# Long convolution: image norms taken at the end of the deformable layer, and the forward transform of the next image run during the output of this one

### What does this kernel compute?

```python
def _gn(v, G=32, eps=1e-5):
    B_, C_, H_, W_ = v.shape
    g = v.reshape(B_, G, C_ // G, H_, W_)
    m = jnp.mean(g, axis=(2, 3, 4), keepdims=True)
    s = jnp.var(g, axis=(2, 3, 4), keepdims=True)
    return ((g - m) / jnp.sqrt(s + eps)).reshape(v.shape)

# x: (8, 64, 128, 128)
x = x + _L0_conv_ref(_gn(x), ...)      # spectral encoder
x = x + _L1_conv_ref(_gn(x), ...)      # shifted maxima
x = x + _L2_conv_ref(_gn(x), ...)      # deformable convolution
x = x + _L3_conv_ref(_gn(x), ...)      # long convolution:
#   k_f = rfftn(k, s=(256, 256)) / 256**2      (one kernel per channel, not per image)
#   u_f = rfftn(input, s=(256, 256))
#   out = irfftn(u_f * k_f)[..., :128, :128] + input * bias
```

### Which lines change?

At the end of the deformable layer, VectorE takes statistics of each piece after its residual sum, and keeps mean and variance of each image's channels in `kept`. The loading pass over the images in `image_norms` is gone: one small chain for all 8 images makes the factors from `kept`, turns them and stores 4 rows per image to HBM. The Toeplitz weights are loaded in four parts at the start of `convolve_images`, and the product waits for them part by part. The forward transform of image 0 runs by itself while they load; that of image b+1 runs inside the output part of image b, tile after tile, with its loads issued from ScalarE's queue (the first two tiles from SyncE's). The input tiles have two buffers instead of four. The output part has two buffers, `ci_outs`, in which the residual is loaded, scaled, summed in place, and from which it is stored; a load into one waits for the store from it to land. The diff, cut to its core:

```diff
+
+            def statistics(k):
+                for i in range(k, k + 2):
+                    dve.wait_ge(s["added"], i + 1)
+                    last = nc.vector.bn_stats(st["raw"][:, i, :], out(i).rearrange("p r w -> p (r w)"))
+                if k == 14:
+                    last.then_inc(s["chain"], 1)
             dve.sem_inc(g["own"], 1)
...
+                if k >= 4:
+                    statistics(k - 4)
             sum_pieces(14)
+            statistics(12)
+            statistics(14)
+            dve.wait_ge(s["chain"], 12)
+            link(dve, s["chain"], 13, nc.vector.bn_aggr(st["mv"][:], st["raw"][:].rearrange("p k s -> p (k s)")))
+            nc.vector.tensor_copy(t.kept[:, bass.ds(t.b, 1), :].rearrange("p b k -> p (b k)"), st["mv"][:])
     clear(nc, [s["chain"], s["act"], s["added"], s["restored"]] + list(g.values()))
 
 
...
-def long_conv(nc, a, scratch):
+def long_conv(nc, a, scratch, kept):
+    norm_rows = nc.dram_tensor("norm_rows", (B, 4, C), F32, kind="Internal").ap()
+    image_norms(nc, a, kept, norm_rows)
+    convolve_images(nc, a, scratch, norm_rows)
 
...
-def image_norms(nc, a, scratch, norms, toep, toep_in):
+def image_norms(nc, a, kept, norm_rows):
...
+            def _(pe):
+                pe.wait_ge(consts, 48)
+                nc.tensor.matmul(pm[:, 0:B], pair[:], kept[:, :, 0], start=True, stop=True).then_inc(mean_done, 1)
+                pe.wait_ge(chain, 3)
+                nc.tensor.matmul(pm[:, B:2 * B], pair[:], dev[:, :, 1], start=True, stop=True).then_inc(var_done, 1)
+                pe.wait_ge(chain, 13)
+                nc.tensor.transpose(pm[0:4 * B, 64:64 + C], rows[0:C].rearrange("p b k -> p (b k)"), ident[:]).then_inc(turn_done, 1)
...
+        def both(sp, out, in_, signal):
+            for g in range(2):
+                sp.dma_start(out[64 * g:64 * g + 64], in_[64 * g:64 * g + 64]).then_inc(signal, 16)
+
+        def load_rows(sp, b, k, signal):
+            sp.dma_start(nb[:, k:k + 2, :].rearrange("p k c -> p (k c)"),
+                         norm_rows[:, k:k + 2, :].rearrange("b k c -> b (k c)")[bass.ds(b, 1), :].broadcast_to([P, 2 * C])).then_inc(signal, 16)
+
+        def load_x(eng, b, q):
+            eng.dma_start(tiles[:, q % 2], src[b][:, 4 * q:4 * q + 4, :]).then_inc(x_in[q % 2], 16)
+
+        def normalise(dve, q):
+            dve.wait_ge(x_in[q % 2], 16 * (q // 2 + 1))
+            if q == 0:
+                dve.wait_ge(norms_in, 16)
+            nc.vector.tensor_tensor(tiles[:, q % 2], tiles[:, q % 2], row(0, q), ALU.subtract).then_inc(s["centred"], 1)
+            dve.wait_ge(s["centred"], q + 1)
+            nc.vector.tensor_tensor(tiles[:, q % 2], tiles[:, q % 2], row(1, q), ALU.mult).then_inc(s["scaled"], 1)
+
+        def forward(pe, q):
+            pe.wait_ge(s["scaled"], q + 1)
+            for g in range(2 * q, 2 * q + 2):
+                if g >= 2:
+                    pe.wait_ge(s["rows_copied"], g - 1)
+                for j in range(2):
+                    last = nc.tensor.matmul(p1[:, g % 2, 256 * j:256 * j + 256], tiles[:, q % 2, 2 * (g % 2) + j, :], fwd[:], start=True, stop=True)
+                last.then_inc(s["rows_done"], 1)
+
+        def copy_rows(act, b, q):
+
+            for g in range(2 * q, 2 * q + 2):
+                act.wait_ge(s["rows_done"], g + 1)
+                if g % 2 == 1 and q + 2 < NQ:
+                    load_x(act, b, q + 2)
+                for j in range(2):
+                    last = nc.scalar.copy(spec[:, :, :, 2 * g + j], p1[:, g % 2, 256 * j:256 * j + 256].rearrange("p (s f) -> p s f", s=2))
+                last.then_inc(s["rows_copied"], 1)
         with nc.Block() as block:
             @block.sync
             def _(sp):
+                ...
-                sp.wait_ge(toep_in, 16)
-        with nc.Fori(0, B) as b:
+                for k in range(4):
+                    part = toep[:].rearrange("p (s f) w -> p s f w", s=2)[:, :, 32 * k:32 * k + 32, :]
+                    rows = hankel(scratch["ktable"]).rearrange("p (s f) w -> p s f w", s=2)[:, :, 32 * k:32 * k + 32, :]
...
+            def _(act):
+                load_x(act, 0, 0)
+                load_x(act, 0, 1)
+                for q in range(NQ):
+                    copy_rows(act, 0, q)
+
+            @block.vector
+            def _(dve):
+                for q in range(NQ):
+                    normalise(dve, q)
+
+            @block.tensor
+            def _(pe):
+                pe.wait_ge(fwd_in, 16)
+                for q in range(NQ):
+                    forward(pe, q)
+        used = [norms_in, factors_in] + list(s.values()) + x_in + raw_in + stored
+        clear(nc, used)
+
+        def convolve(b, nxt):
             with nc.Block() as block:
                 @block.sync
...
+                    load_rows(sp, b, 2, factors_in)
+                    if nxt is not None:
+                        load_rows(sp, nxt, 0, norms_in)
+                        load_x(sp, nxt, 0)
+                        load_x(sp, nxt, 1)
                     for q in range(NQ + 1):
                         if q < NQ:
                             if q >= 2:
-                                sp.wait_ge(s["out_set"], q - 1)
-                            both(tiles[:, q % 2], src[b][:, 4 * q:4 * q + 4, :], raw_in[q % 2])
+                                sp.wait_ge(stored[q % 2], 32 * (q // 2))
+                            both(sp, outs[:, q % 2], src[b][:, 4 * q:4 * q + 4, :], raw_in[q % 2])
                         if q >= 1:
                             sp.wait_ge(s["out_set"], q)
-                            both(dst[b][:, 4 * q - 4:4 * q, :], tiles[:, 2 + (q - 1) % 2], stored[(q - 1) % 2])
+                            both(sp, dst[b][:, 4 * q - 4:4 * q, :], outs[:, (q - 1) % 2], stored[(q - 1) % 2])
                     for k in range(2):
                         sp.wait_ge(stored[k], 32 * NQ // 2)
 
...
                 @block.gpsimd
                 def _(pool):
-                    pool.wait_ge(s["factor_set"], 1)
-                    row = lambda k, q: nb[:, k, 4 * q:4 * q + 4].rearrange("p (c a) -> p c a", a=1).broadcast_to([P, 4, W])
+                    pool.wait_ge(factors_in, 16)
                     for q in range(NQ):
                         pool.wait_ge(raw_in[q % 2], 32 * (q // 2 + 1))
-                        nc.gpsimd.tensor_tensor(tiles[:, q % 2], tiles[:, q % 2], row(2, q), ALU.mult).then_inc(s["base_mult"], 1)
+                        nc.gpsimd.tensor_tensor(outs[:, q % 2], outs[:, q % 2], row(2, q), ALU.mult).then_inc(s["base_mult"], 1)
                         pool.wait_ge(s["base_mult"], q + 1)
-                        nc.gpsimd.tensor_tensor(tiles[:, q % 2], tiles[:, q % 2], row(3, q), ALU.add).then_inc(s["based"], 1)
+                        nc.gpsimd.tensor_tensor(outs[:, q % 2], outs[:, q % 2], row(3, q), ALU.add).then_inc(s["based"], 1)
 
...
+                        if nxt is not None and g in (4, 8):
+                            normalise(dve, g // 4 - 1)
 
                     def output(q):
                         dve.wait_ge(s["back_done"], q + 1)
                         dve.wait_ge(s["based"], q + 1)
-                        if q >= 2:
-                            dve.wait_ge(stored[q % 2], 32 * (q // 2))
-                        nc.vector.tensor_tensor(tiles[:, 2 + q % 2], p4[:, q % 2, :].rearrange("p (c w) -> p c w", c=4)[:, :, ::-1], tiles[:, q % 2], ALU.add).then_inc(s["out_set"], 1)
+                        o = outs[:, q % 2]
+                        nc.vector.tensor_tensor(o, p4[:, q % 2, :].rearrange("p (c w) -> p c w", c=4)[:, :, ::-1], o, ALU.add).then_inc(s["out_set"], 1)
                     for q in range(NQ):
                         dve.wait_ge(s["turn_done"], q + 1)
                         if q >= 1:
                         if q >= 1:
                             output(q - 1)
+                        if nxt is not None and 2 <= q + 1 < NQ:
+                            normalise(dve, q + 1)
 
                 @block.scalar
                 def _(act):
...
                         nc.scalar.copy(turned[:, 0, :], p2[:, q % 2, 0, :]).then_inc(s["turn_copied"], 1)
+                        if nxt is not None and q >= 1:
+                            copy_rows(act, nxt, q - 1)
+                    if nxt is not None:
+                        copy_rows(act, nxt, NQ - 1)
 
                 @block.tensor
...
                     for g in range(NG):
+                        if g % 8 == 0:
+                            pe.wait_ge(toep_in[g // 8], 32)
                         if g >= 2:
...
-        clear(nc, [consts, toep_in])
+                        if nxt is not None:
+                            forward(pe, q)
+            clear(nc, used)
+        with nc.Fori(0, B - 1) as b:
+            convolve(b, (b + 1) % B)
+        convolve(B - 1, None)
+        clear(nc, [consts, fwd_in] + toep_in)
 
```

(155 more changed lines are left out.)

### What did one profiled run look like?

One profiled execution on the slowest core, in us unless ns is written; L12 is line 12 of the kernel. 1 busy time (PEld: TensorE's weight loads), 2 busy tenths in 40 slices (PEclk: granted clock), 3 DMA queues, 4 the chain that ended last, 5 costly groups with the idle time before them and its releaser, 6 DMA issues. The chain is left out here.

```text
span 10795.2 us, 103424 instructions
## 1 busy us (share of the span) xinstructions
PE 7780.2 (72%) x34407; PEld 4082.4 (38%) x34408; DVE 6770.7 (63%) x9253; ACT 2181.5 (20%) x3180; POOL 4772.3 (44%) x2911
## 2 busy tenths in 40 slices
PE   5777578787656776597948759394879893287887
PEld 5666355555222322232312213131223231166666
DVE  3878312121778887787958769395879795533333
ACT  2444233232101000011101111110111111123232
POOL 0000457674011111187957759395779793021212
PEclk8666578788888888798969879696989896699999
DMA  5334543442332222201001010200110104722222
GB/s 99 63 63 78 158 111 90 110 104 71 74 67 52 57 57 60 63 17 32 1 25 32 16 41 1 56 1 25 32 32 1 32 1 102 140 71 70 75 66 76
DMA packets 643576, 625.65 MB, mean 58 GB/s; under 512 B 129946, under 2 KB 524357, under 8 KB 638104
## 3 DMA queue, kind: packets, MB, share of 16 engines
q1 hardware_dynamic: 603852, 568.06, 23.6%
q0 software_dynamic: 37408, 43.07, 1.6%
q10 hardware_dynamic: 1928, 9.47, 0.3%
HBM read 459.25 MB, written 161.12 MB: 57 GB/s over the span
## 5 line engine op out<-in xcount | busy, mean ns | idle before, releaser
L1677 POOL TENSOR_TENSOR df_work<-df_work 128x1024 f32<-128x1024 f32 (+1 forms) x1280 | 3094.7, 2418 | 704.8 <-DVE df_work L1736 529.7
L1736 DVE TENSOR_TENSOR df_work<-df_pmix,df_x 128x1024 f32<-128x1024 f32 (+1 forms) x1664 | 1891.6, 1173 | 162.3 <-PE df_pmix L1602 151.8
L1602 PE MATMUL df_pmix<-df_work,df_mix 32*128 32x512 f32 x6400 | 1504.9, 671 | 120.7 <-DVE df_work L1736 112.0
L1576 PE MATMUL df_pa<-df_x,df_field_taps 128*114 128x512 f32 x2304 | 1163.1, 625 | 194.7 <-PEq L43 93.1
L1233 POOL TENSOR_TENSOR sm_prod<-sm_prod,sm_raws 128x512 f32<-128x512 f32 x128 | 222.7, 1740 | 1526.1 <-DVE sm_prod L1225 1526.1
L1602 PEld LDWEIGHTS df_pmix<-df_work,df_mix 32*128 32x128 f32 x6400 | 440.7, 190 | 1117.0 <-DVE df_work L1736 787.8
L2366 POOL TENSOR_TENSOR ci_tiles<-ci_tiles,ci_nb 128x512 f32<-128x512 f32 x128 | 133.9, 1046 | 1495.3 <-DMA ci_tiles<-map_x 1495.3
L1590 PE MATMUL df_pspread<-df_fields,df_spread 115*128 115x512 f32 x1536 | 770.9, 640 | 0.0
L1576 PEld LDWEIGHTS df_pa<-df_x,df_field_taps 128*114 128x114 f32 x2304 | 367.1, 179 | 934.4 <-issue 880.6
L1167 PE MATMUL sm_conv<-sm_x,sm_w 128*128 128x512 f32 x1280 | 601.1, 616 | 135.7 <-DVE sm_prod L1225 109.4
L1647 ACT COPY df_work<-df_pspread 128x512 f32<-128x512 f32 x256 | 150.0, 586 | 2520.8 <-PE df_pspread L1590 2520.8
(11 more groups left out here) (472 smaller groups left out, 12680.7 us busy)
## 6 DMA issues: line engine op xcount, KB each, us to landing
ci_tiles<-map_x SPq DMA_DIRECT2D x512, 128.0 KB, 2.7
row_gathered<-arg_x SPq DMA_DIRECT2D x80, 512.0 KB, 11.2
df_x<-map_x SPq DMA_DIRECT2D x18, 2112.0 KB, 21.9
fm_x<-arg_x SPq DMA_DIRECT2D x18, 2080.0 KB, 21.6
in_x<-map_x SPq DMA_DIRECT2D x18, 2048.0 KB, 21.5
sm_x<-map_x SPq DMA_DIRECT2D x16, 2080.0 KB, 21.0
fu_x<-arg_x SPq DMA_DIRECT2D x16, 2048.0 KB
fu_work<-arg_x SPq DMA_DIRECT2D x256, 128.0 KB
```

Of the source, the lines that this page charges most:

```text
L1576: last = nc.tensor.matmul(t.pa[0:FIELDS, :], t.field_taps[:, tap, :], x[:, 1 + 4 * k + ky:5 + 4 * k + ky, 1 + kx:1 + kx + W], start=(tap = ...
L1602: last = nc.tensor.matmul(t.pmix[:, (STEPS * k + j) % 2, i, :], t.mix[part][row:row + STRIP, e, :], t.coefs[row:row + STRIP, part, :], sta ...
L1677: nc.gpsimd.tensor_tensor(acc, acc, product(k, j), ALU.add).then_inc(s["pool_added"], 1)
L1736: nc.vector.tensor_tensor(out, src, shifted(k, row, col, distance, len(which)), ALU.mult).then_inc(s["mix_read"], 1)
```

### How fast was the old version?

| | before |
|---|---|
| median time of 3 runs | 10797.75 us (10788.62 to 10804.32) |
| the profiled execution | 10796.98 us, span 10795.2 us |
| TensorE busy over the span | 7780.2 us (72%) |
| VectorE busy | 6770.7 us (63%) |
| GpSimd busy | 4772.3 us (44%) |
| ScalarE busy | 2181.5 us (20%) |
| GELU of the deformable layer's end, ScalarE, per image (16 pieces) | 11.4 us |
| statistics pass over 8 images, VectorE, 128 elements each (512) | 99.8 us, 279 ns each |
| forward transform of image 0, first copy on ScalarE to the end of the last | 38 us (9385.09 to 9423.14 us) |
| norm of a tile, VectorE: subtract, scale | 692 and 685 ns |
| residual of a tile, GpSimd: multiply, add | 1046 and 1045 ns |
| sum of an output tile, VectorE | 690 ns |
| issue of one load or store of a half tile on SyncE | 0.65 us |
| load of a half tile (128 KB), issue to landing | 2.7 us |
| 40 us of output alone (9510 to 9550 us): TensorE, VectorE, GpSimd busy | 24.72, 11.69, 20.02 us |
| 40 us of output alone: granted TensorE clock, share of full speed | 0.92 |

### What was expected?

It took VectorE to bound the deformable layer's end and the turn of two in-place buffers to pace the convolution's output. The sum 10797 - 212 + 92 - 58 gave about 10620 us, range 10530 to 10710 us.

### Did it help?

The kernel now needs 2.7% less time.

| | before | after |
|---|---|---|
| median of 4 runs each | 10800.33 us | 10511.8 us (10506.93 to 10515.5) |
| ratio to before | | 0.9734, 95% interval 0.9717 to 0.9751 |
| span of the profiled execution | 10795.2 us | 10513.7 us |

What follows compares the result with a forecast made beforehand.

Steps and rivals of the forecast that it cites:

- third term: Convolution's period: forward goes under the output, which slows to 11 us per two tiles; 165 us an image, 58 us less.
- The prediction's rival: Convolution's output: ScalarE-queue loads, in-place buffers, VectorE's order add up; 8.2 us a tile, period 208, about 10960 us; slower: 0.05.
- First term: Kernel table's store to first product: separate norm pass goes, small chain and 16.8 MB load beside forward stay; 212 us less.
- Second term: Deformable layer's end: 16 added statistics passes of 0.68 us per image on VectorE's path, with aggregation about 92 us more.

### Why was the prediction wrong?

The prediction had the direction and the three terms; it was 108 us too slow (10620 against 10511.8 us), outside its range. The failed step is the third term, the convolution's period: it accounts for 68 of the 108 us. The first two terms add 19 and 17 us in the same direction; a miss of their size alone would have stayed inside the range. The rest is rounding.

**The causes of the gain.** There are two, of like size. The separate pass for the norms went away: with that alone the kernel took 10663 us instead of 10792 us, a net 129 us. The pipelined convolution brought the rest: 147 us by the spans of that kernel and of the full change. Inside the second part the forward transform under the output is the mechanism: with everything else of the change in place and the forward moved behind the output, the period of an image rose from 157.3 to 192.9 us and the kernel took 10771 us. The prediction's rival, in which loads, buffers and VectorE's order add up to 8.2 us a tile, did not come about: a tile took 5.6 us on average.

**First term, forecast 212 us less: 231 us less.** From the kernel table's store to the first product it took 338.2 us before and takes 107.2 us now; the prediction had 120 us for the latter. Its small chain measured 14.5 us to the first load instead of 25 us. The 16.8 MB load and the forward beside it, forecast as 95 us, took 93 us; with the load ahead of the forward, as only the norms were changed, this stretch was 19 us longer. The rest of the gap, 6 us, is the start of the first product before, which seven periods put at 9417 us and the trace has at 9423 us.

**Second term, forecast 92 us more: 75 us more.** The path was right, VectorE has no idle time before these passes. The size was taken from the duration of one pass, 0.68 us. In a row the passes start closer together, as VectorE's timeline after the change shows:

```profile
9107.54 2.46 DVE L1993 BATCH_NORM_STATS2 dfo_raw<-df_out 128x6 f32<-128x512 f32 x4
9110.03 0.59 DVE L2012 BATCH_NORM_AGGREGATE dfo_mv<-dfo_raw 128x2 f32<-128x96 f32 x1
```

Four passes end after 2.46 us, 0.6 us each. The Trainium skill ("Perfetto Trace Analysis", section "Optimizing Scalar/DVE Operations") gives each VectorE instruction on SBUF an access overhead of about 60 ns, and says that the profile shows about twice this, as the write-acknowledgement half overlaps with the next instruction. These rows agree in kind and size: a pass lasts 0.68 us by itself, and the next starts 0.6 us after it, an overlap of some 0.08 us. GpSimd's first piece of image 0 and last piece of image 7 at the deformable layer's end, before (first row) and after, give the price over seven images (ns, then first and last start):

```profile
L1978 POOL TENSOR_SCALAR df_x<-df_x,df_scale_in x64: 762/778/822, 5051.7 to 9015.4; 128x512 f32<-128x512 f32 x64
L1978 POOL TENSOR_SCALAR df_x<-df_x,df_scale_in x64: 758/768/771, 5050.4 to 9085.9; 128x512 f32<-128x512 f32 x64
```

3963.7 us became 4035.5 us: 10.3 us an image and not 11.5 us. The eighth paid only 5.0 us (from that last piece to the table's store, 69.6 us before and 74.6 us after). That its last passes ran while the layer's last stores landed is likely: the next stage's first load is issued 3.9 us after the end of the last store's issue before the change and 3.6 us after it. No run took this apart.

**Third term, forecast 58 us less: 126 us less. This is the step that failed.** The mechanism, the turn of an in-place buffer, was right in the main; the size of the period was not. The prediction charged eight images 165 us each, 1320 us: 88 us for 16 output tiles, 59 us for the product, 18 us for head, tail and end of block. Seven images took 157.3 us and the last, which has no forward beside its output, 145.0 us: 1246 us. (The same stretch before the change was 1372 us, not 1378 us.) In the seven images 84.0 us on average lie between the first and the last sum, 15 steps of 5.6 us and not 16 of 5.5 us, and 73.3 us outside. In the last image it is 73.3 us, 15 steps of 4.9 us, and 71.7 us. So per image some 4 us were too much in the tiles and 4 us in the rest, where the 18 us had no row behind them; in the last image it was 15 and 5 us.

That 5.5 us a tile met the 5.6 us beside the forward was luck in part. The prediction summed one turn of an in-place buffer to 9.6 us for two tiles and added 1.4 us for wake-ups, a term that no row shows. In the last image a turn took 9.9 us on average, so 0.3 us of the 1.4 were there. In the seven others it took 11.2 us, but with the forward moved behind the output 10.2 us, so that most of the allowance was filled by a cost which the prediction did not name. One turn of image 0, in the timeline after the change:

```profile
9362.07 0.69 DVE L2436 TENSOR_TENSOR ci_outs<-ci_p,ci_outs 128x512 f32<-128x512 f32 x1 [1.78 <-POOL ci_outs L2415]
...
9363.35 1.39 SPq L2317 DMA_DIRECT2D out<-ci_outs  x2
...
9366.88 1.46 SPq L2317 DMA_DIRECT2D ci_outs<-map_x  x2
...
9370.82 1.04 POOL L2413 TENSOR_TENSOR ci_outs<-ci_outs,ci_nb 128x512 f32<-128x512 f32 x1 [3.30 <-DMA ci_outs<-map_x]
...
9373.08 0.69 DVE L2436 TENSOR_TENSOR ci_outs<-ci_p,ci_outs 128x512 f32<-128x512 f32 x1 [2.84 <-POOL ci_outs L2415]
```

The cost lies in the two transfers of the turn. On average over the seven images it is 3.8 us from the store's issue to the load's issue, and 3.4 us with the forward moved behind; from there to GpSimd it is 4.0 and 3.6 us. That is 0.8 of the 1.0 us.

**The mechanism of the pace.** The prediction said that one turn of an in-place buffer (store, load, GpSimd, sum) gives the pace. The sums bear it out: of the time that VectorE sat idle before them, nearly all was ended by GpSimd's second operation (busy us, mean ns, idle before):

```profile
L2436 DVE TENSOR_TENSOR ci_outs<-ci_p,ci_outs 128x512 f32<-128x512 f32 x128 | 88.2, 689 | 294.2 <-POOL ci_outs L2415 292.1 <-PE ci_p L2501 2.1
```

Without GpSimd's two operations, 2.1 us of the turn, the last image went from 4.9 to 4.5 us a tile, not to 3.8 us. The turn is right for the change as it stands, but SyncE's own loop, landing of the store just issued plus three issues, is a second limit 0.4 us below it. What the two buffers cost can be read from the kernel with the forward moved behind the output: 77.2 us from the first to the last sum of image 0, where the kernel with only the norms changed, which has separate buffers for residual and sum, had 60.5 us.

**The queue.** That the tiles' loads are issued from ScalarE's queue matters little: with these loads on SyncE's queue the period rose by 2.9 us and the kernel took 10536 us. The Trainium skill ("DMA: Bandwidth & Descriptors", section "Issuing engines are not separate DMA queues") says that transfers run on the same 16 DMA engines whichever engine starts them, and that several issuers only save the issuing time. That run agrees: the 14 issues moved took 0.46 us each on SyncE, 6.4 us an image, and the period rose by less.

**Left open.** Why store and load land later beside the forward was not tried by itself. The tiles' loads, 3.7 MB an image on the same DMA engines, are the likely cause. VectorE's order and TensorE (73 us busy of the 87 us from the first to the last sum of image 0) explain little of it: from GpSimd's start to the sum it is 2.4 us beside the forward and 2.3 us with the forward moved behind the output.

### What carries over to other kernels?

A pass that only reloads data for statistics can be priced by the stretch that it holds, not by its busy time: here 99.8 us of VectorE work held over 200 us of the span (338.2 us from the kernel table's store to the first product with it, 126.3 us without), and moving it to where the data already lay cost 75 us. Work that is moved under another stage should be charged with the pace of that stage measured between its steps, n tiles having n - 1 of them, and every image that lacks the added work should be counted by itself. When buffers are merged to make room, look for in-order waits on the issuing queue: where it waits for the store that it has just issued, every tile pays a landing, here 4.5 us a tile with the three issues behind it, in the last image without GpSimd's operations, although there are two buffers.

### What did the runs show of the hardware that was not expected?

While the Toeplitz weights load, the DMA engines are full, at 290 GB/s, and the tile loads from the other queue land in 6.5 us instead of the 3.4 us that they take in the output part of image 0. The DMA issues after the change, 9160 to 9270 us (KB each, median us from issue to landing):

```profile
lc_toep<-kernel_rows SPq DMA_DIRECT2D x8, 2048.0 KB, 21.5
ci_tiles<-map_x ACTq DMA_DIRECT2D x16, 256.0 KB, 6.5
```

and the busy time by stretch there (us, busy of TensorE, weight load, VectorE, ScalarE, GpSimd, granted clock, DMA share, GB/s):

```profile
9180.00:9200.00 20.00, 11.86 (x31) 8.56 (x32) 5.45 (x8) 6.82 (x14) 0.00 (x0) 0.64 1.20 292
9200.00:9220.00 20.00, 9.52 (x25) 6.61 (x24) 4.79 (x7) 5.55 (x12) 0.00 (x0) 0.71 1.21 291
```

So the forward of image 0 costs little beside the load even though each of its loads takes about twice as long: from the kernel table's store to the first product it is 107.2 us with the forward beside the load and 126.3 us with the load ahead of it. The 128 KB stores of the output held their median of 2.5 us with other traffic (2.6 us beside the forward), but not each of them: the slowest of image 0 took 4.5 us, and such a landing lies in the turn of a buffer.
